# A graph layer on one core: 72 of 96 edge scatters also wait for the landing three places back

## The chip, the cores and the metric

The kernel runs on one core of one Trainium2 chip. The metric is the time of one execution on the device in microseconds (us), the median of the timed runs.

## What is computed

One layer of a graph network on 384 nodes with 1024 features, in float32: a 16-head attention whose scores get a mask made from 12,288 edges, a mixer branch, and a mixture of experts that picks one expert for the whole graph. What matters here is the mask: each edge writes the weight of its type at its place (src, dst) of a 384 x 384 table, later edges win over earlier ones, and places without an edge are minus infinity.

```
def _build_mask(edge_index, edge_type, edge_type_weights, dtype):
    src, dst = (edge_index[0], edge_index[1])
    w = jax.nn.softplus(edge_type_weights)
    mask = jnp.full((N, N), -jnp.inf, dtype=dtype)
    mask = mask.at[src, dst].set(w[edge_type - 1])
    ...
scores = jnp.einsum('hnd,hmd->hnm', q2, k2) * scale + mask[None]
attn = jax.nn.softmax(scores, axis=-1)
```

The reference takes the layer norm of x ahead of it, adds the outputs of attention and mixer to x, and adds the experts' output to that.

## The kernel before

**Staging.** A first phase (about 15 to 173 us of the profile) runs 32 projection jobs on TensorE, `column_job` (L1323 and L1328): a weight block of 128 x 1024 comes in by a DMA from SP (`load_weights`, L347), ScalarE makes its high part (L557), VectorE its low part (L930), and 24 matmuls of 128 x 384 multiply it with the transposed input. Then V2 (`row_block`, L1333), one K2 job, and V2's other half follow, up to about 210 us. From there eight head pairs run: score matmuls (L1449), softmax on VectorE and ScalarE, transposes through DRAM, and the product with V, beside more projection jobs. Output projections and the expert end the kernel.

**The mask.** It is made beside the first phase. The edges are cut into 96 groups of 128, one edge to a partition. VectorE's `job(a)` compares three groups with their keys (L986) and writes the three columns of `where` (L993), the places to write to, of which duplicates within a group are sent out of bounds. There is one `job(a)` for each of the 32 projection jobs, in VectorE's queue between the evacuations and the splits of the weights, so it advances as TensorE's jobs do.

GpSimd then writes the groups into DRAM with one indirect DMA each, `indirect_dma_start` at L473: `k` is the group's number in the order of issue, `CJ` = 3 groups belong to a job. Order has to be kept among edges that can hit the same place. For that the edges are cut into four runs (`STREAMS` = 4), each with a table of its own in DRAM, and the scatters go round the four tables by `QUARTERS` = (1, 2, 3, 0). A scatter waits for its `where` and for the landing of all earlier scatters of its own table, that is, of the one four places back:

```
g = QUARTERS[k % STREAMS]
pool.wait_ge(where_ready, k // CJ + 3)
pool.wait_ge(scattered[g], 16 * (k // STREAMS + 1 + (g == 0)))
```

So at most four are in flight. Each landing adds 16 to `scattered[g]`; the table's first fill adds 16 too, and table 0 gets one more DMA, the diagonal.

**After the last scatter** GpSimd reads the four tables back (L482), three into `U` and the last into `mask`. VectorE folds the later ones over the earlier ones, `fold_table` (L1010, L1012) and `merge_tables` (L1019, L1022), in its queue between the last splits of the weights of V2 and the first softmax. The first softmax step (L1094) reads `mask`. GpSimd's queue has nothing else between the first scatter and the last table read: what stands behind a waiting scatter is the later scatters and these reads.

Of the kernel before, what the change touches and what calls it, by code (L numbers as in the profile page):

```python
# [32 lines left out]
CH = E // P  # L33
CJ = 3
STEPS = CH // CJ
STREAMS = 4
DEEP = CH // STREAMS
QUARTERS = (1, 2, 3, 0)
DEAD = 262144.0
EXPERTS = 8  # L40
# [69 lines left out]
def gps_layer(nc, x, out, weights, conv, down, upT, up_b, down_b, conv_b, disc, bias_cols,  # L110
              rows, edge_weights, edge_rows, edge_cols, consts):
    with ExitStack() as ctx:
# [3 lines left out]
        def sem(name):  # L116
            return ctx.enter_context(nc.semaphore(name))
# [145 lines left out]
        scattered = [sem(f"scattered{g}") for g in range(STREAMS)]  # L263
# [173 lines left out]
        def _(pool):  # L437
# [17 lines left out]
            pool.wait_ge(w_in[A_USES[0][0]], 16)  # L455
            for g in QUARTERS:
                pool.dma_start(tables[g].rearrange("(t p n) o -> p t (n o)", t=NT, p=P),
# [10 lines left out]
            for k in range(CH):  # L468

                g = QUARTERS[k % STREAMS]  # L470
                pool.wait_ge(where_ready, k // CJ + 3)
                pool.wait_ge(scattered[g], 16 * (k // STREAMS + 1 + (g == 0)))
                pool.indirect_dma_start(  # L473
                    tables[g], bass.IndirectOffsetOnAxis(ap=where[:, k:k + 1], axis=0),
                    evalue[:, k:k + 1], None, bounds_check=N * N - 1,
                    oob_is_err=False).then_inc(scattered[g], 16)
            for g, into in [(1, later[0]), (2, later[1]), (3, later[2]), (0, mask[:])]:
                pool.wait_ge(scattered[g], 16 * (DEEP + 1 + (g == 0)))
                if g == 0:
# [1185 lines left out]
```

## Time and profile before

| | us |
|---|---|
| three timed runs | 504.32, 499.53, 504.02 |
| their median | 504.02 |
| the profiled execution | 497.32 |
| its span, first instruction to last | 495.5 |
| TensorE busy | 470.6 (95%) |
| VectorE busy | 343.3 (69%) |
| ScalarE busy | 258.4 (52%) |
| GpSimd busy | 153.0 (31%), of it 102.1 in the 96 scatters |

Times in the profile count from the start of the span. PE is TensorE's matmuls, PEld its weight loads, DVE VectorE, ACT ScalarE, POOL GpSimd, SP the engine that issues most DMAs. The granted clock is a share of TensorE's full speed.

### The profile page before, as it was taken

Reading aid. Unit: us, or ns where it says so; the run is one execution under the profiler, and the core shown is the slowest. Engines: PE = TensorE matmul, PEld = TensorE weight load, DVE = VectorE, ACT = ScalarE, POOL = GpSimd, SP = SyncE. Lnnn points to the kernel's source line nnn. Section 1 sums busy time; section 2 is a strip of 40 time slices with the busy share of each in tenths; the row PEclk is TensorE's granted clock in tenths of the full one; section 3 lists DMA queues with packets and bytes.
Section 4 is the critical chain, followed back from the end, with each engine's and each line's share of the span. In section 5 each row is a group of like instructions: output and inputs, shape, how many; then the busy total and the mean of one; then the engine's idle time right before and its main releaser. Section 6 shows DMA issues by size and latency. Waiting matters only on the chain.

```text
span 495.5 us, 7322 instructions
## 1 busy us (share of the span) xinstructions
PE 470.6 (95%) x2521; PEld 432.5 (87%) x2521; DVE 343.3 (69%) x790; ACT 258.4 (52%) x423; POOL 153.0 (31%) x177
## 2 busy tenths in 40 slices
PE   7999999828988999999999999999999999999996
PEld 5999989717987988899999999999998888888885
DVE  6969867225645333768897898878867796487294
ACT  4634333113313224296997979879777353144170
POOL 3246767774775660010111021121213300040100
PEclk9999999957999999999999999999999999999999
DMA  8878757422761667337667676776759873301363
GB/s 231 311 238 230 233 151 206 114 60 74 183 168 32 193 198 265 107 132 229 223 203 238 200 220 204 215 234 204 228 190 304 335 254 129 126 0 44 119 265 127
DMA packets 39081, 91.92 MB, mean 186 GB/s; under 512 B 7442, under 2 KB 20338, under 8 KB 38916
## 3 DMA queue, kind: packets, MB, share of 16 engines
q1 hardware_dynamic: 33604, 83.15, 52.7%
q0 software_dynamic: 4864, 7.45, 4.6%
q10 hardware_dynamic: 576, 0.85, 0.5%
q8 instruction: 20, 0.33, 0.3%
q14 instruction: 17, 0.14, 0.1%
HBM read 77.96 MB, written 13.47 MB: 185 GB/s over the span
## 4 chain that ended last, share of the span: by engine, by line
PE 88%; issue 4%; DVE 4%; ACT 2%; DMA 1%; DVEq 0%; ACTq 0%
PE PS L1323 34%; PE PS L1333 26%; PE PS L1328 17%; PE PS L1461 4%; PE PS L1449 2%; PE PS L1585 1%; PE PS L1391 1%; PE PS L1311 1%; DVE stats L857 1%; ACT U L680 1%; PE PS L1589 1%; DMA U<-x 1%; ACT w_hi L557 1%; DVE U L1110 1%; DVE U L1299 1%
## 5 line engine op out<-in xcount | busy, mean ns | idle before, releaser
L930 DVE TENSOR_TENSOR w_lo<-raw,w_hi 128x1024 fp32r<-128x1024 f32 x86 | 104.6, 1228 | 51.8 <-ACT w_hi L557 51.7
L557 ACT ACTIVATE w_hi<-raw 128x1024 fp32r<-128x1024 f32 x87 | 90.9, 1054 | 73.8 <-PE PS L1333 46.6
L473 POOL DMA_INDIRECT table<-evalue,where x96 | 102.1, 1064 | 53.6 <-issue 32.0
L1323 PE MATMUL PS<-xT_lo,w_hi 128*128 128x384 f32 x320 | 62.6, 335 | 1.1 <-issue 1.1
L1323 PE MATMUL PS<-xT_hi,w_hi 128*128 128x384 f32 x320 | 62.2, 335 | 0.0
L1328 PE MATMUL PS<-xT_hi,w_lo 128*128 128x384 f32 x320 | 62.0, 334 | 0.0
L1323 PEld LDWEIGHTS PS<-xT_lo,w_hi 128*128 128x128 f32 x320 | 55.9, 188 | 1.9 <-issue 1.9
L1323 PEld LDWEIGHTS PS<-xT_hi,w_hi 128*128 128x128 f32 x320 | 56.5, 189 | 0.0
L1328 PEld LDWEIGHTS PS<-xT_hi,w_lo 128*128 128x128 f32 x320 | 56.1, 188 | 0.0
L619 ACT ACTIVATE T_hi<-PS,bias 128x384 fp32r<-128x384 f32 x24 | 13.8, 576 | 59.5 <-remote 35.9
L1333 PE MATMUL PS<-w_hi,T_hi 128*128 128x512 f32 x144 | 40.1, 391 | 0.0
L1333 PE MATMUL PS<-w_hi,T_lo 128*128 128x512 f32 x144 | 39.9, 389 | 0.0
L1001 DVE SCALAR_TENSOR_TENSOR T_lo<-PS,bias,T_hi 128x384 fp32r<-128x384 f32 x24 | 14.7, 614 | 35.5 <-ACT T_hi L619 17.9
L986 DVE SCALAR_TENSOR_TENSOR U<-U,V,cst 128x128 f32<-128x128 f32 x96 | 33.6, 350 | 6.9 <-DMA U<-key_dram 3.9
L1333 PE MATMUL PS<-w_lo,T_hi 128*128 128x512 f32 x144 | 37.8, 389 | 0.0
L505 POOL CAST vs<-V 128x384 fp32r<-128x384 f32 x8 | 4.3, 543 | 98.0 <-PE PS L1461 71.6
L1333 PEld LDWEIGHTS PS<-w_hi,T_lo 128*128 128x128 f32 x144 | 27.0, 188 | 5.7
L1333 PEld LDWEIGHTS PS<-w_lo,T_hi 128*128 128x128 f32 x144 | 27.0, 188 | 5.6
L1333 PEld LDWEIGHTS PS<-w_hi,T_hi 128*128 128x128 f32 x144 | 27.0, 188 | 5.2
L1110 DVE STREAM_TRANSPOSE U<-U 128x384 f32<-128x384 f32 x48 | 24.0, 551 | 8.9 <-DMA turn<-U 8.9
L680 ACT ACTIVATE U<-U,nmax 128x384 f32<-128x384 f32 x48 | 28.9, 604 | 1.5 <-DVE nmax L1098 1.4
L687 ACT ACTIVATE U<-U,rsum 128x384 f32<-128x384 f32 x48 | 25.8, 604 | 0.0
(248 smaller groups left out, 816.0 us busy)
## 6 DMA issues: line engine op xcount, KB each, us to landing
raw<-weights SPq DMA_DIRECT2D x84, 512.0 KB
turn<-U SPq DMA_DIRECT2D x16, 576.0 KB, 3.5
U<-turn SPq DMA_DIRECT2D x64, 144.0 KB, 3.0
U<-key_dram SPq DMA_DIRECT2D x32, 192.0 KB
mask<-weights SPq DMA_DIRECT2D x9, 512.0 KB
table<-Q POOLq DMA_DIRECT2D x4, 576.0 KB
V<-conv SPq DMA_DIRECT2D x4, 512.0 KB, 5.6
U<-table POOLq DMA_DIRECT2D x3, 576.0 KB, 6.3
```

Source lines behind the costliest of these rows:

```text
L473: pool.indirect_dma_start(tables[g], bass.IndirectOffsetOnAxis(ap=where[:, k:k + 1], axis=0), evalue[:, k:k + 1], None, bounds_check=N * N ...
L557: act.activation(w_hi[slot][:], raw[slot][:], ACT.Copy).then_inc(hi_ready[slot], 1)
L680: act.activation(prob[:, h, t, :], prob[:, h, t, :], ACT.Exp, bias=nmax[:, h, t:t + 1], scale=SCALE, accum_out=ssum[:, h, t:t + 1]).then_i ...
L687: act.activation(prob[:, h, t, :], prob[:, h, t, :], ACT.Copy, scale=rsum[:, h, t:t + 1]).then_inc(prob_ready, 1)
L930: dve.tensor_tensor(w_lo[slot][:], raw[slot][:], w_hi[slot][:].bitcast(F32), ALU.subtract).then_inc(lo_ready[slot], 1)
L986: dve.scalar_tensor_tensor(out=key_junk, in0=key_row[:, s, c * P:(c + 1) * P], scalar=ekey[:, ch0 + c:ch0 + c + 1], in1=tri, op0=ALU.is_eq ...
L1001: dve.scalar_tensor_tensor(out=dst[1][:, j, :], in0=PS[:, A_BANKS[a % 4], 0:N], scalar=bias[:, a:a + 1], in1=dst[0][:, j, :].bitcast(F32), ...
L1110: dve.transpose(blocks.rearrange("p (c m t i) -> p t m c i", c=NQ, m=NT, t=NT)[:, t], prob[:, h, t, :].rearrange("p (m c i) -> p m c i", m ...
L1323: pe.matmul(o, w_hi[slot][:, k * P:(k + 1) * P], src[part][:, k, :], start=(k == 0 and part == 0), stop=False)
L1328: last = pe.matmul(o, wl, src[0][:, k, :], start=False, stop=(k == KB - 1))
L1333: return pe.matmul(bank, src[part][:, 2 * kp + k2, t * P:(t + 1) * P], weights_in[slot][:, k2 * HALF:(k2 + 1) * HALF], start=start, stop=stop)
L1461: last = pe.matmul(PS[:, 7, 0:N], vs[:, m, h, :], probT[part][:, m, :], start=(m == 0 and part == 0), stop=(m == NT - 1 and part == 1))
```

## The change

A constant `PACED` = 3 * 96 / 4 = 72 is added. For 3 <= k < 72 a scatter waits, besides what it waits for already, until the scatter three places back has landed, so that at most three are in flight. The last 24 scatters wait as they did. The landings have all been waited for anyway one scatter later, so the order of the writes is as it was, and nothing else of the kernel is touched.

```diff
@@ -35,6 +35,7 @@
 STEPS = CH // CJ
 STREAMS = 4
 DEEP = CH // STREAMS
+PACED = 3 * CH // 4
 QUARTERS = (1, 2, 3, 0)
 DEAD = 262144.0
 EXPERTS = 8
@@ -470,6 +471,9 @@
                 g = QUARTERS[k % STREAMS]
                 pool.wait_ge(where_ready, k // CJ + 3)
                 pool.wait_ge(scattered[g], 16 * (k // STREAMS + 1 + (g == 0)))
+                if 3 <= k < PACED:
+                    back = QUARTERS[(k - 3) % STREAMS]
+                    pool.wait_ge(scattered[back], 16 * ((k - 3) // STREAMS + 2 + (back == 0)))
                 pool.indirect_dma_start(
                     tables[g], bass.IndirectOffsetOnAxis(ap=where[:, k:k + 1], axis=0),
                     evalue[:, k:k + 1], None, bounds_check=N * N - 1,
```

## Rows read from the trace of the kernel before

**Rows 1.** The page's part 4, shares of the chain that ended last, by engine

```profile
PE 88%; issue 4%; DVE 4%; ACT 2%; DMA 1%; DVEq 0%; ACTq 0%
```

**Rows 2.** TensorE by stretch: from:to, length, busy (instructions), granted clock, DMA share, GB/s

```profile
64.37:70.31 5.94, 4.85 (x25) 1.00 0.51 169
70.31:95.27 24.96, 24.96 (x144) 1.00 0.67 179
95.27:117.91 22.64, 9.34 (x25) 0.63 0.12 33
143.13:156.58 13.45, 9.61 (x50) 1.00 0.17 54
...
235.00:300.00 65.00, 65.00 (x397) 1.00 0.66 208
```

**Rows 3.** The chain in order of time: start, length, what

```profile
70.31 2.77 PE PS L1323 x16
...
74.47 2.77 PE PS L1323 x16
```

**Rows 4.** Timeline of GpSimd: start, length, operation, [idle before it <- what ended that]

```profile
30.20 1.08 POOL L473 DMA_INDIRECT table<-evalue,where  x1 [5.26 <-DVE where L993]
...
48.47 1.34 POOL L473 DMA_INDIRECT table<-evalue,where  x1 [0.30 <-issue]
...
54.61 1.15 POOL L473 DMA_INDIRECT table<-evalue,where  x1 [0.59 <-DMA table<-evalue,where]
...
66.16 0.97 POOL L473 DMA_INDIRECT table<-evalue,where  x1 [0.59 <-issue]
68.68 0.97 POOL L473 DMA_INDIRECT table<-evalue,where  x1 [1.55 <-issue]
...
77.31 1.72 POOL L473 DMA_INDIRECT table<-evalue,where  x1 [0.35 <-issue]
...
83.92 0.97 POOL L473 DMA_INDIRECT table<-evalue,where  x1 [0.78 <-DMA table<-evalue,where]
...
94.48 0.97 POOL L473 DMA_INDIRECT table<-evalue,where  x1 [0.47 <-issue]
...
111.94 0.97 POOL L473 DMA_INDIRECT table<-evalue,where  x1 [0.30 <-issue]
...
118.69 1.21 POOL L473 DMA_INDIRECT table<-evalue,where  x1 [5.78 <-DVE where L993]
...
151.93 0.97 POOL L473 DMA_INDIRECT table<-evalue,where  x1 [0.30 <-issue]
156.50 1.82 POOL L473 DMA_INDIRECT table<-evalue,where  x1 [3.60 <-DVE where L993]
```

**Rows 5.** GpSimd's busy time in line 473 alone, by stretch (instructions)

```profile
30.00:60.00 30.00, 21.78 (x20) 1.00 0.79 230
60.00:94.00 34.00, 24.30 (x23) 1.00 0.65 183
```

**Rows 6.** Timeline of GpSimd, VectorE and TensorE from the last scatter to the first scores

```profile
179.52 1.08 POOL L473 DMA_INDIRECT table<-evalue,where  x1 [0.30 <-issue]
180.59 2.36 POOL L482 DMA_DIRECT2D U<-table  x3
183.65 0.76 POOL L482 DMA_DIRECT2D mask<-table  x1 [0.69 <-DMA table<-evalue,where]
...
207.60 1.57 DVE L1022 COPY_PREDICATED mask<-U 128x1152 f32<-128x1152 uint32 x1
...
210.06 0.44 PE L1449 MATMUL PS<-T_hi,q_hi 64*128 64x384 f32 x2
```

**Rows 7.** Line 482 (the table reads): landing; line 473: durations in ns

```profile
DMA to landing us min/median/max: 5.3/6.8/8.5
...
L473 POOLq MOVE  x96: 29/29/35, 29.4 to 178.1; - x96
```

**Rows 8.** Who GpSimd's scatters waited for: us in total, times, longest

```profile
POOL table L473 <- DMA table<-evalue,where: 6.9, 8, 2.1
```

## The prediction

> **What bounds the kernel now.** I read the page's chain that ended last first: TensorE is 88% of it, 4% is "issue", and no GpSimd or scatter stands in it [rows 1]. So a change to the scatters can only act through something that TensorE waits for. Next comes TensorE's busy time by stretch [rows 2]. A stretch such as 70.31 to 95.27 is busy throughout at full clock, six jobs in 24.96 us; the chain in order of time gives the same size of one job, from 70.31 to 74.47: 4.16 us [rows 3]. In three stretches it is otherwise:
>
> - 64.37 to 70.31 is one job in 5.94 us: 1.78 lost
> - 95.27 to 117.91 is one job in 22.64 us: 18.48 lost, and 0.26 more in the next job at the clock that fell meanwhile
> - 143.13 to 156.58 is two jobs in 13.45 us: 5.13 lost
>
> Together 25.65 us. The chain's "issue", 4% or 20 us, is nearly all here: the engine waited for nothing the profile names. Nothing of the kind is lost from 235 to 300 us, where no scatter runs [rows 2].
>
> The timeline of GpSimd stands beside this [rows 4]. The long stall begins at 95, while scatters start back to back, 0.97 us each and 0.30 between them, a step of 1.27. GpSimd has then started 44 of them (20 before 60 us, 23 before 94, and the one at 94.48 [rows 5]), though it has keys for more. It goes on at that pace until it is out of keys at 112.9; TensorE is at full rate from 115. The third stall does the same: GpSimd runs out at 152.9 and TensorE is back at 155. The short one ends with a pause of GpSimd, 67.13 to 68.68. So the reading that I go by is: TensorE is starved while scatters follow each other densely, and a stall, once begun, lasts until GpSimd pauses for about 1.5 us or more. No row shows how the one starves the other; that part is inference from coincidence in time.
>
> How far the scatters may slip is read from the far end [rows 6]. The last scatter starts at 179.52; three tables' reads are issued at once and land in 5.3 to 6.8 us, the fourth is issued at 183.65 and lands 8.5 us later, at 192.2. VectorE's last copy into the mask, 1.57 us long, ends at 209.17, and the scores start at 210.06. The mask could stand at 192.2 plus that copy, at 193.8 or a little later for the folds ahead of it; I take 194.5, 15 us after the last scatter starts. Slack today: about 14.7 us.
>
> **The change, part by part.** It removes nothing and moves nothing. It adds 69 waits (k = 3 to 71) in GpSimd's queue.
>
> *The waits' own instructions.* No row shows one alone. The nearest are the 29 ns MOVE of the same line [rows 7] and the whole 0.30 us gap ahead of a scatter [rows 4]; so 2 to 21 us of GpSimd's time, and I take 0.05 each, 3.5 us. GpSimd's cover for that is the difference between the jobs' pace, 4.16 / 3 = 1.39 us a scatter, and its own 1.27. Without that cover it would be 3.5 us later at the end, inside the slack of 14.7.
>
> *How often the new wait holds.* What matters is the time from a scatter's start until GpSimd can start the one that waited for it. Two waits of today show it, because the stream's wait, four places back, was what held: 48.47 to 54.61 is 6.14 us, 77.31 to 83.92 is 6.61 [rows 4]. But that wait held only 8 times of 92 [rows 8], so these are the slow ones. From below: in a dense run three steps are 3.81 us, and a scatter that lands within that isn't felt. The middle of 3.81 and 6.1 is 4.95, and, rounded to 4.9, I take it: three scatters in 4.9 us, 1.63 us each, against (94.48 - 30.20) / 43 = 1.49 today.
>
> Here a rule of the Trainium skill speaks against the change doing anything. "DMA: Bandwidth & Descriptors", section "Anatomy of one DMA", puts the fixed cost of a GpSimd DMA at about 2.0 us, nearly all of it the wait for the write to be confirmed. By it the third landing back is always past before 3.81 us are over, the added waits never hold, and the sum is zero. The eight waits that held at 6 us and more disagree for the time in which weights stream; no row here contradicts it for the quiet stretches.
>
> *What is queued behind.* Behind a waiting scatter stand only the later scatters, then the four table reads. SP's queue, ScalarE's and VectorE's wait for nothing of it until the folds of the tables. At 1.63 us the scatter of k = 71 starts at 30.2 + 71 x 1.63 = 145.9, and 24 more steps at today's 1.49 put the last one at 181.7, where it now starts at 179.52: the table reads go out about where they do now. With 2.0 us a step up to k = 71 it would be 208.0, with 1.4 us 165.4.
>
> *What the pauses give.* At 1.63 us a third of the gaps between scatters grow from 0.3 to over 1 us, where now the rows ahead of 112.9 and of 152.9 have 0.30 [rows 4]. If dense runs are what starves TensorE, the three stalls go: -25.65 us, and the scores could start at 184.4. They can't be that early, because the mask comes 15 us after the last scatter: 181.7 + 15 = 196.7, so 12.3 us are given back. TensorE could cover some 5 us of that with one job and the score matmuls, but the softmax of the first pair has to go through VectorE and ScalarE all the same, so I count no cover. If the last scatter starts at 186 instead, 16.6 us are given back. A stall in the unpaced last quarter costs nothing as long as it is shorter than this wait. Sum: -25.65 + 12.3 = -13, with -18 (5 us of cover) and -9 (186) as its ends.
>
> The profiled execution took 497.32 us for a span of 495.5; the median of the three timed runs is 504.02, 6.7 above. 13 less than the one is 484, than the other 491. If the extra 6.7 are longer stalls, they would go too; I lean to the median and say 490.
>
> **Rivals.**
>
> 1. *The pauses break up the stalls* (forecast): 490, own range 480 to 497, chance 0.42.
> 2. *One stall remains, and it is longer*, since more keys are waiting when it begins: 18 scatters instead of the 14 burned from 94.48 to 112.9, 23 us for one stall where three cost 25.65. Nearly nothing: 502, range 498 to 508, chance 0.16.
> 3. *The wait hardly ever holds*, because nearly every scatter releases its follower within the 3.81 us of three steps: then the stalls stay as they are and the time with them, 504. The eight waits that held are against it; that 84 of 92 did not hold is for it. Chance 0.10. (This is what the Trainium skill's "Anatomy of one DMA" would make of the change.)
> 4. *The stalls come as before and last longer* (the other side). For it: in a stall the scatters start 1.27 us apart with nothing held, so the added wait doesn't interrupt one, and only 8 waits held at all, so slow landings may be too rare to bind on. By 95 us four scatters fewer are done, (64.3 / 1.49) - (64.3 / 1.63), that is 5 us more of the long stall; from 118.69 to 145 another 26.3 us give (26.3 / 1.39) - (26.3 / 1.63), three fewer, 4 us more of the third. +9: 513, range 508 to 518. Against it: the short pause at 67 ended a stall. It decides from the point at which the pauses do not reach about 1.5 us. Chance 0.23.
> 5. *The mask becomes the bound*, with landings near 6 us and 2.0 us a scatter: end of the scatters at 208.0, 28.5 late, less 14.7 of slack: +14, 518. It starts to cost once the last scatter starts after about 194. Fewer scatters in flight should land sooner, which speaks against it. Chance 0.09.
>
> **How the numbers follow.** Predicted 490. Leaving out the far end of case 1 and the far ends of cases 4 and 5, the range is 481 to 513. Faster by over 1% (below 499): case 1 and a little of case 2, 0.46. Within 1%, about what a measurement of this kernel can tell from no change: the rest of case 2, case 3 and the nearest part of 4, 0.26. Slower: 0.28.
>
> **What would show it.** In the profile after: GpSimd's waits for the scatter's landing rise from 8 to some 30 or more, and the mean step from 1.49 to about 1.63 up to k = 71; if they stay near 8, case 3. TensorE's stretch from 30 to 145 us shows no loss, or one; "issue" in the chain falls from 4% to under 1%, and a wait of VectorE for the table's DMA, or of TensorE ahead of the scores, appears near 190 to 200. The scores start near 197 instead of 210.06. Wrong would be: "issue" at 4% or more with GpSimd again running out of keys at a stall's end (case 4), or the scores later than 210 with VectorE idle for the table (case 5). If the stalls vanish although the waits hardly hold, dense scatters were not their cause.

## The result

Changed kernel: 491.74 us (median of 42 runs) against 499.49 us for the kernel before (median of 42). The ratio is 0.9914, 95% interval 0.9889 to 0.9938: under 1% faster. It stands closer to 1 than the two medians (0.984) do, because it leaves out runs more than 1.5% above the fastest of their kernel, and the kernel before spreads over 491 to 505 us. One of the 42 runs of the changed kernel took 935.42 us; it has no trace, and nothing here explains it. The profiled executions are 497.32 us before and 489.88 after, spans 495.5 and 488.1.

The page's chain that ended last, in the kernel after, answers to [rows 1]:

```profile
PE 77%; issue 6%; DVE 5%; POOL 5%; DMA 5%; ACT 1%; SPq 1%; POOLq 0%; DVEq 0%
PE PS L1327 30%; PE PS L1337 20%; PE PS L1332 15%; POOL table L477 5%; PE PS L1465 4%; PE PS L1453 2%; PE PS L1589 1%; PE PS L1395 1%; DMA U<-x 1%; DMA U<-table 1%; DMA table<-evalue,where 1%; PE PS L1315 1%; DVE w_lo L934 1%; PE PS L1593 1%; DMA turn<-U 1%
```

Line numbers in this part of the kernel are four higher than before. GpSimd's scatters (L477) and the table reads now stand in the chain, which had neither. TensorE by stretch in the kernel after (from:to, length, busy, granted clock, DMA share, GB/s), for [rows 2]:

```profile
22.88:131.20 108.32, 108.32 (x627) 1.00 0.64 192
145.00:158.00 13.00, 13.00 (x63) 1.00 0.52 159
158.00:180.00 22.00, 18.79 (x86) 0.99 0.32 96
180.00:190.00 10.00, 4.49 (x7) 0.50 0.02 1
```

TensorE's three stalls of the first phase are gone. One long one has come in the last part, where the scatters are unpaced. TensorE's timeline (start, length, [idle before it <- what ended that]) has no gap from 165 to 175.5 and gaps from there to 192.5; these are the rows at its two ends:

```profile
174.91 0.62 PE L1337 MATMUL PS<-w_lo,T_hi 128*128 128x512 f32 x2
176.16 0.39 PE L1337 MATMUL PS<-w_lo,T_hi 128*128 128x512 f32 x1 [0.64 <-issue]
...
192.51 2.29 PE L1337 MATMUL PS<-w_hi,T_lo 128*128 128x512 f32 x5 [1.54 <-issue]
```

GpSimd's timeline shows the pace in three pieces, for [rows 4]:

```profile
53.86 1.07 POOL L477 DMA_INDIRECT table<-evalue,where  x1 [2.16 <-DMA table<-evalue,where]
55.23 0.97 POOL L477 DMA_INDIRECT table<-evalue,where  x1 [0.30 <-issue]
56.51 1.35 POOL L477 DMA_INDIRECT table<-evalue,where  x1 [0.30 <-issue]
59.51 1.27 POOL L477 DMA_INDIRECT table<-evalue,where  x1 [1.65 <-DVE where L997]
61.08 0.97 POOL L477 DMA_INDIRECT table<-evalue,where  x1 [0.30 <-issue]
62.70 0.97 POOL L477 DMA_INDIRECT table<-evalue,where  x1 [0.65 <-issue]
65.58 0.97 POOL L477 DMA_INDIRECT table<-evalue,where  x1 [1.91 <-DMA table<-evalue,where]
...
156.65 0.97 POOL L477 DMA_INDIRECT table<-evalue,where  x1 [0.31 <-issue]
...
188.50 0.97 POOL L477 DMA_INDIRECT table<-evalue,where  x1 [0.30 <-issue]
```

In the stretch shown, the first of each group of three waits, for 1.6 to 2.2 us, and the two behind it follow with little or no wait. At 59.51 the view names VectorE's keys as the releaser, but that is a `where` of a later job, which happened to be written last (58.64 us); VectorE's jobs come every 2.9 us here, GpSimd takes 5.7 for three, and its own keys had long been there. So what held it was, by this argument, the landing. It is not so everywhere: from 127.36 to 137.57 eight scatters follow each other with 0.30 or 0.31 us between them, and TensorE loses nothing there. On average, from k = 0 to 71, three scatters take (156.65 - 30.26) / 71 x 3 = 5.34 us. Who GpSimd's scatters waited for, in the kernel after, for [rows 8]:

```profile
POOL table L477 <- DMA table<-evalue,where: 22.9, 14, 3.5
```

And VectorE's timeline ahead of the first softmax of the kernel after, for [rows 6]:

```profile
195.83 0.76 DVE L1014 TENSOR_SCALAR U<-U 128x1152 f32<-128x1152 f32 x1 [0.88 <-DMA U<-table]
...
202.60 1.67 DVE L1026 COPY_PREDICATED mask<-U 128x1152 f32<-128x1152 uint32 x1
204.31 0.55 DVE L1098 CUSTOM_DVE_ANT_0 U<-PS,mask 128x384 f32<-128x384 f32 x1
```

The mask is complete at 204.27, that is 15.8 us after the last scatter starts, and the softmax starts at once. Before, it was complete at 209.17, 29.7 us after.

### The profile page after: what moved, and what is told of

Same layout as the page of the kernel before. It is cut to its first block, busy times and chain, and to the rows that moved or that the text cites. A ratio compares the mean times of both kernels' runs of the same rounds, so it can differ in the third digit from the quotient of the medians.

```text
span 488.1 us, 7322 instructions
## 1 busy us (share of the span) xinstructions
PE 469.6 (96%) x2521; PEld 432.3 (89%) x2521; DVE 343.6 (70%) x790; ACT 258.3 (53%) x423; POOL 153.9 (32%) x177
## 3 DMA queue, kind: packets, MB, share of 16 engines
q0 software_dynamic: 4864, 7.45, 4.7%
HBM read 77.96 MB, written 13.47 MB: 187 GB/s over the span
## 4 chain that ended last, share of the span: by engine, by line
PE 77%; issue 6%; DVE 5%; POOL 5%; DMA 5%; ACT 1%; SPq 1%; POOLq 0%; DVEq 0%
PE PS L1327 30%; PE PS L1337 20%; PE PS L1332 15%; POOL table L477 5%; PE PS L1465 4%; PE PS L1453 2%; PE PS L1589 1%; PE PS L1395 1%; DMA U<-x 1%; DMA U<-table 1%; DMA table<-evalue,where 1%; PE PS L1315 1%; DVE w_lo L934 1%; PE PS L1593 1%; DMA turn<-U 1%
## 5 line engine op out<-in xcount | busy, mean ns | idle before, releaser
L934 DVE TENSOR_TENSOR w_lo<-raw,w_hi 128x1024 fp32r<-128x1024 f32 x86 | 104.4, 1226 | 64.6 <-ACT w_hi L561 55.4
L477 POOL DMA_INDIRECT table<-evalue,where x96 | 101.7, 1059 | 62.7 <-issue 27.6
L1337 PE MATMUL PS<-w_hi,T_hi 128*128 128x512 f32 x144 | 42.4, 402 | 4.6 <-issue 4.5
L1337 PE MATMUL PS<-w_hi,T_lo 128*128 128x512 f32 x144 | 41.2, 399 | 2.4 <-issue 2.4
L1337 PE MATMUL PS<-w_lo,T_hi 128*128 128x512 f32 x144 | 39.8, 399 | 3.6 <-issue 3.6
L623 ACT ACTIVATE T_hi<-PS,bias 128x384 fp32r<-128x384 f32 x24 | 13.8, 576 | 40.8 <-PE PS L1332 38.2
```

The source lines that it names most:

```text
L477: pool.indirect_dma_start(tables[g], bass.IndirectOffsetOnAxis(ap=where[:, k:k + 1], axis=0), evalue[:, k:k + 1], None, bounds_check=N * N ...
L934: dve.tensor_tensor(w_lo[slot][:], raw[slot][:], w_hi[slot][:].bitcast(F32), ALU.subtract).then_inc(lo_ready[slot], 1)
L1337: return pe.matmul(bank, src[part][:, 2 * kp + k2, t * P:(t + 1) * P], weights_in[slot][:, k2 * HALF:(k2 + 1) * HALF], start=start, stop=stop)
```

## The experiments

Theory: dense scatters on GpSimd starve TensorE, pauses prevent it, and with the stalls gone the last scatter's time sets the end, through the mask. Sixteen kernels were run; all diffs of e1 to e3, e5, e7, e8, e10 to e12 and e14 to e16 are against the kernel before, the others against the changed one.

### What starves TensorE

**e1, no scatters.** The wait four places back and the scatter are left out of the loop:

```diff
                 pool.wait_ge(where_ready, k // CJ + 3)
-                pool.wait_ge(scattered[g], 16 * (k // STREAMS + 1 + (g == 0)))
-                pool.indirect_dma_start(tables[g], ...).then_inc(scattered[g], 16)
...
-                pool.wait_ge(scattered[g], 16 * (DEEP + 1 + (g == 0)))
+                pool.wait_ge(scattered[g], 16 * (1 + (g == 0)))
```

> The kernel before with its 96 edge scatters and their waits left out; everything around them stays, the table reads still wait for the last keys. The mask then lacks the edges, so this tells only what the time is without scatters. Theory (dense scatters starve TensorE): all 25.65 us that the first phase lost are gone, the scores start near 184.5 us instead of 210.06, time 497.3 - 25.7 = about 472 us. Rival (the gaps of TensorE have another source, say its own instruction supply): the gaps stay, 495 to 500 us.

472.84 us, ratio 0.957 (0.949 to 0.965). TensorE by stretch:

```profile
30.00:145.00 115.00, 115.00 (x665) 1.00 0.62 188
145.00:180.00 35.00, 35.00 (x165) 1.00 0.59 202
```

Nothing is lost. The span is 471.0 us against 495.5, 24.5 less, and the medians are 23.7 apart, close to the 25.65 us that the prediction read off the chain. So about 473 us is the least that any pacing could reach.

**e2, scatters with every index but 0 out of bounds.**

```diff
-                    evalue[:, k:k + 1], None, bounds_check=N * N - 1,
+                    evalue[:, k:k + 1], None, bounds_check=0,
```

> The kernel before with the bound of each scatter set to 0, so that all 96 are still issued, but every index except 0 is dropped and almost nothing is written; the mask lacks the edges. Theory A (what starves TensorE is GpSimd's work of making descriptors, 0.97 us of every 1.27): the stalls stay and the time too, 491 to 504 us. Theory B (it is the small writes on the DMA engines and in memory): the stalls go, about 472 us.

493.63 us against 496.53. The stalls stay (TensorE by stretch, then line 473):

```profile
30.00:145.00 115.00, 106.80 (x572) 0.94 0.54 167
...
L473 POOL DMA_INDIRECT table<-evalue,where x96: 970/974/1746, 29.3 to 172.0; - x96
```

A scatter out of bounds takes GpSimd the same 0.97 us at the least and stalls TensorE all the same, and the time is that of theory A. But the profile does not show that the writes are gone. Queue 0 of the DMA part (packets, MB, share), in the kernel before, in e2 and in e1:

```profile
q0 software_dynamic: 4864, 7.45, 4.6%
q0 software_dynamic: 4864, 7.45, 4.7%
q0 software_dynamic: 1792, 7.39, 4.3%
```

The DMA engines carried as many packets for e2 as for the kernel before, 32 a scatter more than e1, and the page counts 13.47 MB written for both, 13.42 for e1. So e2 does not part GpSimd's making of the scatters from the packets that they become. (The Trainium skill, "DMA: Bandwidth & Descriptors", section "SWDGE vs HWDGE vs iDMA", says that GpSimd computes these descriptors in software and appends them to rings in on-chip memory. The first half fits the 0.97 us; no run here shows the rings.)

**e5, a clear in place of each scatter.**

```diff
+        pad = sb("pad", [P, 512], F32)
+        padded = sem("padded")
...
-                pool.indirect_dma_start(tables[g], ...).then_inc(scattered[g], 16)
+                pool.memset(pad[:], 0.0).then_inc(padded, 1)
+                pool.wait_ge(padded, k + 1)
```

The two waits on `scattered` are changed as in e1.

> The kernel before, with each of the 96 scatters replaced by a clear of 512 columns of a spare tile and a wait for it (about 0.55 us of work, a step of 1.3 us), so GpSimd is as often at work but makes no descriptors; the mask lacks the edges. Theory (making the descriptors of the scatters starves TensorE): no stalls, like the kernel without scatters, 472 to 475 us. Rival (any dense work of GpSimd starves it): stalls, 485 to 500 us.

472.64 us, ratio 0.953 (0.945 to 0.962), and no loss from 30 to 180. But GpSimd was never dense here. It was done with three clears in 1.69 us and then waited for VectorE's next keys, for most of the phase over 2 us (GpSimd's timeline):

```profile
67.34 1.69 POOL L474 MEMSET pad<- 128x512 f32 x3 [2.47 <-DVE where L992]
71.50 1.69 POOL L474 MEMSET pad<- 128x512 f32 x3 [2.47 <-DVE where L992]
```

Such pauses might keep stalls away by themselves. So e5 shows only that 96 clears, three at a time, do no harm; whether dense plain work would is not shown.

**What else stands in a stall.** ScalarE is held too, and before TensorE is. It takes up each of TensorE's jobs when the last matmul is done. In the kernel before, ScalarE's timeline, and ahead of it the ends of TensorE's two jobs in question:

```profile
89.56 1.55 PE L1328 MATMUL PS<-xT_hi,w_lo 128*128 128x384 f32 x8
93.72 1.55 PE L1328 MATMUL PS<-xT_hi,w_lo 128*128 128x384 f32 x8
...
86.98 0.58 ACT L619 ACTIVATE T_hi<-PS,bias 128x384 fp32r<-128x384 f32 x1 [2.63 <-PE PS L1328]
100.40 0.58 ACT L619 ACTIVATE T_hi<-PS,bias 128x384 fp32r<-128x384 f32 x1 [11.88 <-remote]
115.43 0.58 ACT L619 ACTIVATE T_hi<-PS,bias 128x384 fp32r<-128x384 f32 x1 [13.50 <-remote]
```

The job before these, done at 86.95, is taken up at 86.98. The one done at 91.11 is taken up 9.3 us late, the one done at 95.27 20.2 us late, and "remote" means that the profile finds nobody who ended the wait. TensorE's first gap in this stall comes only at 95.9. No such wait stands in e1, in e5, or in the first phase of the changed kernel. The ends of matmuls are modelled in the profile, so it does not tell whether the result or its signal was late; but a stall is more than a gap of TensorE.

### Pace by landings

**e4, all 96 paced.**

```diff
-PACED = 3 * CH // 4
+PACED = CH
```

> The changed kernel with all 96 scatters paced instead of 72. Theory (in the quiet tail each scatter lands in about 2 us, so the wait three back never holds there and cannot end a stall): same stall in the tail, last scatter at most 3 us later, 0 to 3 us slower than the changed kernel, 490 to 495 us. Rival (the stall in the tail comes because the tail is unpaced): the stall goes, last scatter near 198, mask at 214, 498 to 503 us.

495.3 us, ratio 1.000 (0.996 to 1.004): the theory's mechanism fell, and the rival's time was too high by 3. The stall in the tail is gone. TensorE by stretch, and who waited (TensorE):

```profile
158.00:185.00 27.00, 27.00 (x129) 1.00 0.34 98
...
PE PS L1332 <- DVE w_lo L934: 13.8, 1, 13.8
```

The last scatter starts at 192.37 instead of 188.50, and TensorE stands 13.8 us for a split that waits in VectorE's queue behind the fold of the tables. So the whole gain of pacing is given back at the mask. The dense run at its end does not test for a stall: from 182.14 on the scatters have 0.30 between them, but TensorE's matmuls go on beside them for 7 us only, until that wait begins.

**e6, half paced.**

```diff
-PACED = 3 * CH // 4
+PACED = CH // 2
```

> The changed kernel with 48 scatters paced instead of 72. Theory (a stall begins only some 20 us after the pauses end and then lasts until the keys in store are used up; the last scatter's time is the other limit): a stall begins near 130 to 145 us, the last scatter starts near 180 to 184 and the time is at most that of the changed kernel, 484 to 492 us. Rival (pacing of the whole phase is needed): stalls as in the kernel before, 493 to 500 us.

495.43 us, from 489.83 to 505.99: in the rival's range. The profiled one, at 489.83, was free of loss to 145 us, with a stall from 175.6 and the last scatter at 185.2. Three runs lie at 504 to 506; that stalls of the phase came back in them is likely, but they have no trace.

**e9, one added wait in three.**

```diff
-                if 3 <= k < PACED:
+                if 3 <= k < PACED and k % 3 == 0:
```

> The changed kernel, but of its 69 added waits only those of k divisible by 3 (the first of each group of three). Theory (the pace is set by the slowest of the landings that a group of three waits for, where the prediction took the mean): the step up to k = 71 falls from 1.78 us towards 1.63, the last scatter starts 5 to 10 us earlier, near 180, and with the mask as the bound the time is 301 us more than that, 481 to 486 us. Rival (nearly all the holding is done by the first of each group already): last scatter near 188, 490 to 493 us.

492.4 us. The rival was right: 13 held waits with 21.0 us against 14 with 22.9, and the last scatter at 189.4. The first of each group already does nearly all the holding, so the pace is not the slowest of three landings; it is the time from a group's first scatter until its follower may start. Where the view names the landing in the changed kernel, that time is 4.5 to 7.0 us, longer than the prediction took for the mean.

### Pace by pauses, up to four in flight

These undo the added wait and put a clear of a spare tile behind some of the scatters (e8's is shown):

```diff
+                if k % 6 == 5:
+                    pool.memset(pad[:], 0.0).then_inc(padded, 1)
+                    pool.wait_ge(padded, k // 6 + 1)
```

With 64 columns the pause between two scatters is 0.94 us instead of 0.30, with 512 columns 1.31.

**e3, 256 columns after every scatter.** 

> The kernel before, without the added wait, but GpSimd clears 256 columns of a spare tile after every one of the 96 scatters and waits for that: about 0.35 us, so a step of some 1.65 us with up to four in flight as before. Theory (the spacing of the scatters matters, not how many are in flight): no stalls, last scatter near 30 + 95 x 1.7 = 192, mask at 208, so the mask is the bound and the time is 495 to 500 us with TensorE idle ahead of the first softmax instead of in the first phase. Rival (the number in flight matters): the stalls come as before, during the phase, and the mask is later than that: 500 to 512 us.

536.21 us, ratio 1.084 (1.075 to 1.093). No loss to 145 us, but a step of 2.1 us, the last scatter at 233.3, and TensorE stands once for 55.3 us:

```profile
PE PS L1333 <- DVE w_lo L935: 55.3, 1, 55.3
```

The expectation had the step too short, and so the time too low; that the mask becomes the bound is as expected.

**e7, 64 columns after every third.** 

> The kernel before, without the added wait; after every third scatter GpSimd clears 64 columns and waits for it, about 0.6 us more, so that a dense run is three scatters and the mean step about 1.5 us, with up to four in flight. Theory (what counts is a pause now and then, and the number in flight doesn't): no or little stall, last scatter near 175, time 474 to 482 us, better than both kernels. Rival (a pause must be as long as a late landing makes it, over 1 us): stalls remain, 488 to 500 us.

493.22 us, ratio 0.999 (0.995 to 1.003). No loss in the phase, but the last scatter is at 195.2, not 175, and the time falls into the rival's range for another reason: the scatters themselves take longer here, 1.21 us in the mean where they took 1.06, up to 2.03.

**e8, 64 columns after every sixth.** 

> The same with the pause after every sixth scatter only, mean step about 1.4 us. Theory: if pauses are what counts, this one is at the edge: a shorter stall than in the kernel before and an earlier last scatter, 476 to 490 us. Rival (pauses of this length do nothing): as before, 491 to 500 us.

482.37 us, ratio 0.974 (0.964 to 0.984), no loss, last scatter at 177.4. Its chain in order of time shows what ends last:

```profile
177.42 0.48 POOL table L475
...
179.76 7.10 DMA U<-table
186.95 0.77 DVE U L1015
187.75 1.56 DVE U L1017
```

**e10, 64 columns after every twelfth.** 

> The kernel before with the short pause (64 columns, about 0.75 us more than no pause) after every twelfth scatter. Theory (stalls come back when the dense runs get long): stalls in the phase again, 486 to 497 us. Rival (any pause at all is enough): none, last scatter near 173, 476 to 479 us.

498.69 us against 501.61 for the kernel before on that chip: the stalls are back, 12.5 us lost from 30 to 145.

**e11, 512 columns after every twelfth.** 

> The same with a wider pause, 512 columns, after every twelfth scatter: about 1.3 us, as much pause in all as the short one after every sixth. Theory A (the total of the pauses counts): as with the short pause after every sixth, 480 to 484 us. Theory B (the length of the dense runs counts): stalls, 486 to 497 us.

483.32 us, ratio 0.975 (0.961 to 0.989). Stalls begin but stay short, 4.8 us lost in the phase.

**e12, as e8 without the pauses of the last 24.** 

> The kernel before with the short pause after every sixth of the first 72 scatters, none in the last 24. Theory (a stall in the tail needs some 20 us of dense scatters to begin, and there are few keys in store): last scatter 2 to 3 us earlier than with pauses throughout, near 175, and the mask the bound: 478 to 482 us. Rival (the pauses in the tail are what kept it free of a stall): a stall in the tail, 483 to 492 us.

Between 482.61 and 504.01, with a stall from 99 to 127, where its code is that of e8. Neither expectation had this, and the stall outlived three of the short pauses. So four kernels were run beside each other on one chip, the kernel before there at 495.46 (482.28 to 502.59).

**e13, the changed kernel.** 

> The changed kernel, on the same chip as the next three, against the kernel before. Theory (landing waits keep the first phase free of stalls, the last scatter near 188 is the bound): 488 to 494 us with little spread, and the kernel before spread over 10 us by the place at which its stalls fall. Rival (the gain depends on the chip): the same as the kernel before within 0.5%.

493.71 us, 491.54 to 495.04: little spread, as expected, no loss to 145 us. But against the kernel before on this chip it is 0.35% lower by the medians, which is the rival's number: whether the gain depends on the chip stays open.

**e14, e8 again.** 

> The short pause after every sixth scatter once more. Theory A (it keeps stalls away): 481 to 485 us in each run. Theory B (it is at the edge, and the run before was lucky): some runs near 482, others 490 to 504 us, as with the pauses in the first 72 only.

485.41 us, but 483.04 to 498.20: theory B. Of the 15 runs of e8, e12 and e14, 9 lie below 486 us, of the 98 of the kernel before 3: short pauses lower the chance of a stall and don't exclude it. The profiled one has its stall where e12 had it (TensorE by stretch):

```profile
30.00:98.00 68.00, 68.00 (x394) 1.00 0.73 206
98.00:130.00 32.00, 24.50 (x81) 0.69 0.22 66
```

**e15, e11 again.** 

> The wider pause after every twelfth scatter once more. Theory A (a pause of about 1.6 us ends each stall that has begun, so stalls are short wherever they begin): 481 to 486 us in each run. Theory B (lucky before): a spread up to 500 us.

483.39 us, 481.94 to 484.39: the time of theory A. But a stall does come, from 167 to 177, in a stretch of twelve scatters without a pause, and it ends while these still follow each other by 0.30 us. So a stall can also end without a pause of GpSimd. And ScalarE has four of its late pick-ups in the phase, 17.0 us in all, where TensorE loses nothing.

**e16, 512 columns after every eighth.** 

> The wider pause after every eighth scatter. If the wide pause ends stalls, these are still shorter than with every twelfth, but the last scatter starts some 3 to 5 us later, near 181: 482 to 486 us with the smallest spread. If pauses don't end stalls: as the kernel before, 491 to 504 us.

483.18 us, 480.88 to 484.58. Both wide patterns beat both kernels: about 2.5% (median over median) below the kernel before and 2.1% below the changed one on the same chip. Their slowest run, 484.58, is below the changed kernel's fastest there, 491.54; of the 11 runs of the kernel before one, at 482.28, is as fast.

### One table for all

Times of the profiled executions in us. "Lost" is 115 less TensorE's busy time from 30 to 145. It understates a stall, since matmuls at the lower clock take longer: the kernel before did 547 matmuls there and e1 665, and 118 matmuls are 20.5 us at 24 in 4.16; its last stall also runs on past 145.

| kernel | lost | last scatter starts | span | span less last scatter |
|---|---|---|---|---|
| before | 14.4 | 179.5 | 495.5 | 316.0 |
| e10 | 12.5 | 181.2 | 493.2 | 312.0 |
| e12 | 10.6 | 181.3 | 492.3 | 311.0 |
| e14 | 8.9 | 179.4 | 493.3 | 313.9 |
| e11 | 4.8 | 177.0 | 480.4 | 303.4 |
| e9 | 1.3 | 189.4 | 490.9 | 301.5 |
| e8 | 0 | 177.4 | 480.2 | 302.8 |
| e15 | 0 | 179.6 | 482.0 | 302.4 |
| e16 | 0 | 182.3 | 482.8 | 300.5 |
| e6 | 0 | 185.2 | 488.0 | 302.8 |
| changed kernel | 0 | 188.5 | 488.1 | 299.6 |
| e13, the same again | 0 | 190.0 | 489.7 | 299.7 |
| e4 | 0 | 192.4 | 493.7 | 301.3 |
| e7 | 0 | 195.2 | 495.9 | 300.7 |
| e3 | 0 | 233.3 | 534.8 | 301.5 |

With little lost in the phase, the span is the last scatter's start plus 300 to 303 us, over 56 us of difference in that start. The kernels with a stall in the tail (the changed one, e6, e9, e13, e15) are on that line as well, so there it costs nothing. e2, without edges in its tables, is left out; it lost 8.2.

## Why the prediction was right and wrong

**Right: what the stalls cost and that pauses take them away.** The sum of 25.65 us for three stalls, read as the cost of the scatters, is close to the 24.5 that e1 saves, and the changed kernel loses nothing to 145 us. Case 1 is what happened. That spacing and not the number in flight matters is supported by e7 and e16, which lose nothing in the phase with pauses and with the limit of four as it was.

**Not borne out: a stall lasts until GpSimd pauses for about 1.5 us.** It fits e12, whose stall outlived pauses of 0.94 us, but e15's ended in the midst of dense scatters. And "TensorE is starved" was too narrow, since ScalarE was held first in the long stall.

**Right: where the gain goes.** "The mask comes 15 us after the last scatter": 15.8. A stall in the unpaced quarter costs nothing: the table shows it. (The sum is for the start of the scores, which TensorE in fact began at 201.17, 3.1 us ahead of the mask; the softmax is what had to wait.) Put the measured last scatter into the prediction's own sum and it gives 188.5 + 15 - 184.4 = 19.1 us given back, -25.65 + 19.1 = -6.5; the spans differ by -7.4.

**Wrong: the pace, and so the last scatter.** The step that failed is "the middle of 3.81 and 6.1 is 4.95, and, rounded to 4.9, I take it". It measured 5.34 us for three scatters, 1.78 a step instead of 1.63: the wait held more often and longer than the middle between a dense run and the slow landings allowed for, nearly always at the first of a group (e9). That is 71 x 0.15 = 10.6 us later at k = 71. The tail's step was mis-sized the other way, 1.33 us instead of 1.49, 3.9 us earlier. Together 6.8 late: 188.5 for 181.7. That takes half of the forecast gain, and -13 became -7.4.

**Wrong: the level.** The prediction leaned to the median of three runs, 504.02, and took 1% off it as "below 499". The kernel before is at 499.49 over 42 runs, so 491.74 lies near the forecast 490 while the ratio is far from the forecast one.

**Signs.** GpSimd's waits were to rise from 8 to 30 or more; they rose to 14 by the view, which names VectorE for some of them as at 59.51, and with 22.9 us for 6.9; mostly only the first of a group waits. The chain's "issue" was to fall under 1%; it is 6%. In part that is GpSimd's dense tail, through which the chain now runs, with 0.30 us ahead of each scatter; one piece of 7.38 us, from 135.13, is a split of weights on VectorE (L934) that stood. The scores start at 201.17, not near 197; the last scatter was 6.8 us late. The added waits' own instructions cost nothing that shows: unheld scatters still have 0.30 us before them.

**The rivals.** Case 2's one long stall did come, but in the unpaced tail and free of cost. Case 3 fails in the paced part, where the wait held for 22.9 us. (The Trainium skill, "DMA: Bandwidth & Descriptors", section "Anatomy of one DMA", has a fixed cost of about 2.0 us; here a held scatter started 4.5 to 7.0 us after the one three back, and the measurement decides.) Case 4 did not happen in the changed kernel; its shape, full stalls in spite of pauses, is that of e10. Case 5 is the bound at a mild size, fully grown in e3.

**Open.** That the 96 indirect DMAs cause the stalls is shown (e1). By what they do it is not: GpSimd's work on them, their packets on the DMA engines, and dense work of GpSimd of any kind are all left standing, since e2 kept the packets and e5 was not dense. Nor is it shown why ScalarE is held ahead of TensorE.

## What to carry to other kernels

When TensorE has gaps that the profile gives to nothing, look at what GpSimd issues densely beside it, and try the kernel with that left out: it prices the gaps at once. Pacing by landings makes the pause depend on how slow the DMAs are; a fixed, rarer pause gave a better time here, with stalls either away or short, if it was long enough (1.31 us served, 0.94 did not always). And follow the slowed queue to its last consumer before counting the gain.

## What the runs showed of the hardware

- 96 indirect DMAs of 128 elements from GpSimd cost this kernel about 24 us (e1: 472.84 against 496.53), with the DMA engines only 12% and 17% busy in the two longer stalls [rows 2], and nearly as much with all indices but 0 out of bounds (e2: 493.63), where the DMA engines still carried 4864 packets on queue 0.
- In a stall ScalarE takes up TensorE's finished jobs late, 9.3 and 20.2 us in the long one of the kernel before, where 0.03 us is usual.
- In a stall the granted clock falls from 1.00 to 0.50, that is from 2.4 to 1.2 GHz: in the kernel after it is 0.50 from 180 to 190, and from 175 to 180 TensorE had been busy for 1.79 of 5 us.
- The stalls are a matter of chance: the same code ran at 483.04 and at 498.20 us on one chip (e14), and one of 19 executions of the kernel before in the job of e1 took 475.27, near the floor.
